# Graph attention on one core: half of a block's first product step one turn later, and the last block's output on VectorE

## The chip, the cores and the metric

One NeuronCore of a Trainium2 chip runs the kernel. The metric is the device time of one execution in microseconds, as the median of several runs. Five engines work side by side and tell each other by semaphores when a result is there: TensorE (PE; its weight loads are listed apart, as PEld), VectorE (DVE), ScalarE (ACT), GpSimd (POOL) and SyncE (SP, which issues transfers).

## The reference

`x` has 8192 rows of 128 numbers, `adj` is 8192 x 8192 with zeros and ones, and `a` holds two vectors of 128.

```python
h = maximum(layernorm(x), 0)
x_tan = arctanh(norm(h)) * h / norm(h)          # norm clipped to [1e-7, 1 - 1e-7]
e = leaky_relu(x_tan @ a[:128] + (x_tan @ a[128:]).T, 0.2)
att = softmax(where(adj > 0, e, -9e15), axis=1)
u = att @ x_tan
u = tanh(norm(u)) * u / norm(u)                  # norm clipped from below to 1e-7
u = where(norm(u) > 0.999, u / norm(u) * 0.999, u)
out = x + u
```

## The kernel before

The rows are taken in 16 blocks of 512 (`NB`, `BLK`; four tiles of 128 rows, `R`). For a block the kernel goes over the 8192 columns in 64 steps of 128 (`ST`). A step's number over the whole run is `g`; `g % 64` is its place in the block.

A step has a mask part and a product part. The mask part (`mask_step`, L830) lets TensorE multiply four 128x128 tiles of the mask with a diagonal matrix into one of five PSUM banks (`mb`). In nine of 16 steps ACT has written a score into the bank before (`score`, L432), and the mask is added; in the others (`D_OF_16`) VectorE adds the score afterwards (`step`, L684, into `t_sb`). ACT then takes the exponential (`exp_step`, L445) into one of four slots of `p_sb`. The product part (`product_step`, L844) multiplies the four 128x128 tiles of `p_sb` with the values `v` (128 columns and one of ones, whose sum is the softmax denominator) and adds them up in PSUM (`acc`). Rows of tiles 0 and 1 are pair 0, rows of tiles 2 and 3 are pair 1. Each product is fp32 and shows as two records, so a step has 8 product records and 4 mask records.

`acc` has three banks. Block b's pairs take banks 2b and 2b + 1, modulo 3 (`bank_of`): pair 0 takes a bank that has long been free, pair 1 the one that pair 0 of the block before has just filled. ACT copies a finished pair to `acc_sb` (`save_acc`, L455), pair 0 after the exponential of the next block's step 2, pair 1 after that of step 3 (`SAVE_AT`). TensorE waits for the copy of pair 0 (`acc_out`) before it multiplies pair 1 of the next block's first step.

The order of TensorE's work is written out by hand at L851: the masks run three steps ahead (`LEAD`), the products one behind (`LAG`). A turn takes two steps: masks g + 3 and g + 4, then products g - 1 and g.

```python
for behind in (g - LAG, g - LAG + 1):
    if 0 <= behind < TOTAL:
        product_step(behind)
```

A step's last product posts `pv_ok`. ACT's exponential of step g waits for `pv_ok` of step g - 4, since they share a slot of `p_sb`. Score g + 4 stands behind exponential g in ACT's order (`AHEAD`), and mask part g waits for score g, where ACT makes it.

The output of a finished block is worked out in pieces between the steps of the next one. GpSimd adds the term for rows without neighbours (`empties`, L349, L352), divides by the denominator and squares (`weighted`, L357, L360), makes three Newton steps for the inverse root (`root`, L366 to L372) and scales and adds x (`finish`, L379, L381). VectorE takes the reciprocal, sums the squares, makes the root's first guess, clips the norm and forms the gain (L689 to L715); ACT takes the tanh (L460). SP stores `ob` (`store`, L277) in one transfer of 256 KB and loads the next x rows into `xb`. VectorE has other work between its steps: row maxima (L627) and masks (L638).

For the last block there is no next one. The same functions run one behind the other after the last product: `save_acc` on ACT (L518), `empties` to `finish` on GpSimd (L408 to L411), `fin_den` to `fin_gain` on VectorE (L766 to L771), and one store on SP.

Of the kernel before, what the change touches and what calls it, by code (L numbers as in the profile page):

```python
# [5 lines left out]
ALU = mybir.AluOpType  # L6
ACT = mybir.ActivationFunctionType
AX_X = mybir.AxisListType.X
F32 = mybir.dt.float32
BF16 = mybir.dt.bfloat16  # L10
I32 = mybir.dt.int32
# [5 lines left out]
def gat_kernel(nc: bass.Bass, x: bass.AP, adj: bass.AP, att: bass.AP, out: bass.AP,  # L17
# [50 lines left out]
    with ExitStack() as ctx:  # L68
# [133 lines left out]
        def bank_of(b, pair):  # L202

            return (2 * b + pair) % 3 * 512
# [31 lines left out]
        def _(sp):  # L236
# [34 lines left out]
            def load_x(b):  # L271
                sp.dma_start(xb[:, :, :], rows(x, b)).then_inc(xb_in, 16)
# [9 lines left out]
            for b in range(3, NB):  # L282
                store(b - 3)
                load_x(b - 2)
                scores(b)
            for b in range(NB - 3, NB):
                store(b)
                if b + 1 < NB:
                    load_x(b + 1)
            sp.wait_ge(out_ok, 16 * NB)  # L290


        @block.gpsimd
        def _(pool):
# [49 lines left out]
            def empties(done):  # L344

                pool.wait_ge(flag_ok, done)
                if done == 1:
                    pool.wait_ge(mu_out, 1)
                chain(G.tensor_tensor(fm[:, :, :], over_tiles(musum[:, :]), over_rows(flag[:, (done - 1) % 2, :], DV),  # L349
                                      ALU.mult))  # L350
                pool.wait_ge(acc_out, 2 * done)
                G.tensor_tensor(acc_sb[:, :, :], acc_sb[:, :, :], fm[:, :, :], ALU.add).then_inc(acc_ok, 1)  # L352

            def weighted(done):

                pool.wait_ge(rden_ok, done)
                G.tensor_tensor(vb[:, :, :], acc_sb[:, :, 0:D], over_rows(fs[:, 0, :], D), ALU.mult  # L357
                                ).then_inc(vb_ok, 1)
                pool.wait_ge(vb_ok, done + 1)
                G.tensor_tensor(sq[:, :, :], vb[:, :, :], vb[:, :, :], ALU.mult).then_inc(sq_ok, 1)  # L360
# [29 lines left out]
            for b in range(NB):  # L390
# [14 lines left out]
                if b + 1 < NB:  # L405
                    diagonals(b + 1)
                load(item + 22, 2)
            empties(NB)  # L408
            weighted(NB)
            root(NB)  # L410
            finish(NB)  # L411


        @block.scalar
        def _(act):
# [99 lines left out]
                    score(g)  # L515
            for b in range(NB):
                act_block(b)
            for pair in range(2):  # L518
                save_acc(NB - 1, pair)
            tanh(NB)  # L520


# [1 line left out]
        def _(dve):  # L524
# [238 lines left out]
            V.tensor_copy(musum[:, :], mu_ps).then_inc(mu_out, 1)  # L763
            for b in range(NB):
                dve_block(b)
            fin_den(NB)  # L766
            fin_squares(NB)
            for stage in range(2):
                fin_seed(NB, stage)
            fin_norm(NB)  # L770
            fin_gain(NB)  # L771


        @block.tensor
        def _(pe):
# [57 lines left out]
                                    start=(is_d(g) and r == 0), stop=True, skip_group_check=True)  # L833
                last.then_inc(masked if is_d(g) else summed, 1)

            def product_step(g):
                b, j = g // ST, g % ST
                pe.wait_ge(exp_ok, g + 1)
                for pair in range(2):
                    if j == 0 and b > 0:  # L840
                        pe.wait_ge(acc_out, 2 * b - 2 + pair)
                    for r in (2 * pair, 2 * pair + 1):
                        c = bank_of(b, pair) + r % 2 * DV
                        last = T.matmul(acc[:, c:c + DV], p_sb[:, g % 4, r * P:(r + 1) * P], v[:, j, :],  # L844
                                        start=(j == 0 and r % 2 == 0), stop=True, skip_group_check=True)
                    if pair == 0 and j == ST - 1:
                        last.then_inc(first_ok, 1)
                last.then_inc(pv_ok, 1)

            TOTAL = NB * ST  # L850
            for g in range(LEAD):  # L851
# [1 line left out]
            for g in range(0, TOTAL + LAG, 2):  # L853

                for ahead in (g + LEAD, g + LEAD + 1):
                    if ahead < TOTAL:
                        mask_step(ahead)
                for behind in (g - LAG, g - LAG + 1):
                    if 0 <= behind < TOTAL:
                        product_step(behind)  # L860


# [20 lines left out]
```

## Time and profile before

| | |
|---|---|
| median of three runs | 1322.21 us (1321.93 to 1323.14) |
| profiled execution, its own time | 1324.15 us |
| its span (first to last instruction) | 1322.4 us |
| TensorE busy | 1249.2 us, 94% of the span |
| TensorE weight loads busy | 1232.4 us, 93% |
| VectorE busy | 1100.1 us, 83% |
| ACT busy | 1091.5 us, 83% |
| GpSimd busy | 593.4 us, 45% |

The span goes from the program's first instruction to its last; the execution's own time has some work around it. A busy TensorE is not one at its peak, since the ends of its records are modelled. The wait of an engine that sets no end costs nothing; what counts is which wait ends last in a stretch.

### The profile page before, as it was taken

The page shows a single profiled execution, that of the slowest core. Times are in us where ns is not written, and L with a number is a line of the kernel's source. Part 1 is how long each engine was busy: PE and PEld are TensorE (multiplying, and loading weights), DVE is VectorE, ACT ScalarE, POOL GpSimd, SP SyncE. Part 2 cuts the span into 40 slices and gives each one's busy share as a digit, 9 for nine tenths or more (in the row PEclk, how much of TensorE's full clock was granted, in tenths as well). Part 3 has the DMA queues.
Part 4 walks back from the last instruction along what each step waited for, and adds up shares of the span by engine and source line. Part 5 has one row for each costly group of instructions (what it writes and reads, how often), then busy time and mean ns, then how long its engine had stood idle before and what let it go on. Part 6 is the DMA issues. An engine that isn't in the chain of part 4 may idle for free.

```text
span 1322.4 us, 31963 instructions
## 1 busy us (share of the span) xinstructions
PE 1249.2 (94%) x12626; PEld 1232.4 (93%) x12626; DVE 1100.1 (83%) x1514; ACT 1091.5 (83%) x1773; POOL 593.4 (45%) x605
## 2 busy tenths in 40 slices
PE   7756999999999999999999999999999999999995
PEld 6745999999999999999999999999999999999995
DVE  8688989888888899888989899888989889888331
ACT  6684888888888888888888888888888878888884
POOL 1112035546455455546455455546455455535112
PEclk9967999999999999999999999999999999999998
DMA  8396664856747574865747574865747575762000
GB/s 191 77 245 129 117 112 89 167 114 117 145 84 153 103 148 95 160 121 112 145 89 153 102 149 94 161 120 110 145 91 152 98 151 97 150 130 50 1 17 9
DMA packets 65559, 155.21 MB, mean 117 GB/s; under 512 B 5440, under 2 KB 30080, under 8 KB 65408
## 3 DMA queue, kind: packets, MB, share of 16 engines
q0 software_dynamic: 36864, 134.23, 54.0%
q1 hardware_dynamic: 28544, 18.93, 5.2%
q8 instruction: 99, 1.62, 0.5%
q14 instruction: 52, 0.43, 0.1%
HBM read 283.12 MB, written 4.24 MB: 217 GB/s over the span
## 4 chain that ended last, share of the span: by engine, by line
PE 53%; DMA 13%; POOL 13%; DVE 11%; issue 8%; ACT 2%; DVEq 0%; SPq 0%; POOLq 0%; ACTq 0%
PE acc L844 42%; DMA adj_sb<-in_adj_dram 12%; PE mb L830 10%; DVE junk L627 4%; POOL fs L369 3%; POOL fs L371 3%; POOL fs L370 3%; DVE t_sb L684 2%; POOL fs L368 2%; POOL adj_sb L330 1%; DVE s_sb L638 1%; POOL fs L366 1%; DVE ob L563 1%; DVE bns L540 1%; ACT mb L432 1%
## 5 line engine op out<-in xcount | busy, mean ns | idle before, releaser
L844 PE MATMUL acc<-v,p_sb 128*128 128x129 f32 x8192 | 1029.8, 279 | 1.5 <-ACT acc_sb L455 1.1
L844 PEld LDWEIGHTS acc<-v,p_sb 128*128 128x128 f32 x8192 | 957.5, 192 | 2.8 <-ACT acc_sb L455 2.0
L627 DVE CUSTOM_DVE_ANT_0 junk<-s_sb,brow 128x2048 bf16<-128x2048 bf16 x248 | 576.3, 2324 | 9.6 <-DMA brow<-b_rows_dram 9.6
L684 DVE SCALAR_TENSOR_TENSOR t_sb<-a8row,nb,mb 128x512 f32<-128x512 f32 x448 | 332.1, 741 | 147.5 <-PE mb L830 147.5
L445 ACT ACTIVATE p_sb<-mb,pbias 128x512 f32<-128x512 f32 x576 | 386.3, 678 | 63.3 <-PE acc L844 61.1
L445 ACT ACTIVATE p_sb<-t_sb,bias 128x512 f32<-128x512 f32 x448 | 322.0, 719 | 120.9 <-DVE t_sb L684 102.0
L432 ACT ACTIVATE mb<-a8row,rbias 128x512 f32<-128x512 f32 x576 | 391.8, 680 | 0.0
L830 PE MATMUL mb<-diag,s_sb 128*128 128x128 bf16 x4096 | 318.6, 220 | 26.1 <-ACT mb L432 15.3
L830 PEld LDWEIGHTS mb<-diag,s_sb 128*128 128x128 bf16 x4096 | 273.7, 98 | 37.6 <-ACT mb L432 20.1
L330 POOL DMA_DIRECT2D adj_sb<-in_adj_dram x256 | 150.0, 595 | 182.1 <-DVE s_sb L638 128.7
L638 DVE TENSOR_SCALAR s_sb<-adj_sb 128x4096 bf16<-128x4096 bf16 x120 | 152.3, 1270 | 32.8 <-issue 19.0
L379 POOL TENSOR_TENSOR ob<-vb,fs 128x512 f32<-128x512 f32 x16 | 44.3, 2767 | 118.8 <-DVE fs L715 118.8
L352 POOL TENSOR_TENSOR acc_sb<-acc_sb,fm 128x516 f32<-128x516 f32 x16 | 43.7, 2728 | 102.4 <-ACT acc_sb L455 102.4
L341 POOL TENSOR_TENSOR diag<-identb,rs 128x512 bf16<-128x512 bf16 x16 | 45.2, 2824 | 70.2 <-DVE rs L677 70.2
L366 POOL TENSOR_TENSOR fs<-fs,con 128x4 f32<-128x4 f32 x16 | 15.8, 988 | 130.5 <-DVE fs L702 130.5
L357 POOL TENSOR_TENSOR vb<-acc_sb,fs 128x512 f32<-128x512 f32 x16 | 29.0, 1814 | 67.5 <-DVE fs L689 67.5
L381 POOL TENSOR_TENSOR ob<-ob,xb 128x512 f32<-128x512 f32 x16 | 47.4, 2960 | 1.3
L360 POOL TENSOR_TENSOR sq<-vb 128x512 f32<-128x512 f32 x16 | 43.6, 2727 | 1.3
L813 PE MATMUL mb<-v,ones 128*128 128x129 f32 x128 | 24.5, 363 | 18.8 <-ACT v L512 12.6
L813 PEld LDWEIGHTS mb<-v,ones 128*128 128x128 f32 x128 | 22.0, 263 | 21.4 <-ACT v L512 14.8
L369 POOL TENSOR_TENSOR fs<-fs 128x4 f32<-128x4 f32 x48 | 38.1, 793 | 3.8
L371 POOL TENSOR_TENSOR fs<-fs 128x4 f32<-128x4 f32 x48 | 38.0, 791 | 3.8
(107 smaller groups left out, 412.1 us busy)
## 6 DMA issues: line engine op xcount, KB each, us to landing
adj_sb<-in_adj_dram POOLq DMA_DIRECT2D x256, 512.0 KB, 7.7
v<-in_x_dram SPq DMA_DIRECT2D x8, 512.0 KB, 7.3
a8row<-a_rows_dram SPq DMA_DIRECT2D x16, 256.0 KB, 7.8
xb<-in_x_dram SPq DMA_DIRECT2D x16, 256.0 KB, 4.0
out_dram<-ob SPq DMA_DIRECT2D x16, 256.0 KB, 2.5
brow<-b_rows_dram SPq DMA_DIRECT2D x4, 512.0 KB, 12.4
avec<-in_att_dram SPq DMA_DIRECT2D x2, 0.5 KB, 3.6
a_rows_dram<-tr_a SPq DMA_DIRECT2D x1, 32.0 KB, 10.0
```

The source lines that it names most:

```text
L330: G.dma_start(adj_sb[:, r * QW:(r + 1) * QW], adj[b * BLK + r * P:b * BLK + (r + 1) * P, k * QW:(k + 1) * QW]).then_inc(adj_in[r], 16)
L369: chain(G.tensor_tensor(w, w, fs[:, 1, :], ALU.mult))
L371: chain(G.tensor_tensor(y, y, w, ALU.mult))
L381: G.tensor_tensor(ob[:, :, :], ob[:, :, :], xb[:, :, :], ALU.add).then_inc(ob_ok, 1)
L432: nc.scalar.activation(mb[g % BANKS][:, :], a8row[:, b % 2 * BLK:b % 2 * BLK + BLK], ACT.Relu, bias=rbias[:, j:j + 1]).then_inc(score_ok, 1)
L445: nc.scalar.activation(p_sb[:, g % 4, :], source, ACT.Exp, bias=offset).then_inc(exp_ok, 1)
L627: V.tensor_tensor_reduce(product, mask_at(item // R, r), brow[:, k * QW:(k + 1) * QW], 1.0, -1.0, ALU.mult, ALU.max, pm[:, r, k:k + 1]).th ...
L638: V.tensor_scalar(mask_at(item // R, r, 2), adj_sb[:, r * QW:(r + 2) * QW], 1.0, None, ALU.min).then_inc(signs, 1)
L684: V.scalar_tensor_tensor(t_sb[:, d % 3, :], a8row[:, b % 2 * BLK:b % 2 * BLK + BLK], nb8[:, j:j + 1], mb[g % BANKS][:, :], ALU.max, ALU.ad ...
L813: last = T.matmul(mu_ps, ones[:, :], v[:, t, :], start=(t == 0), stop=(t == NT - 1))
L830: last = T.matmul(mb[g % BANKS][:, r * P:(r + 1) * P], mask_at(g // SQ, r)[:, j % SQ * P:(j % SQ + 1) * P], diag[:, b % 2 * BLK + r * P:b ...
L844: last = T.matmul(acc[:, c:c + DV], p_sb[:, g % 4, r * P:(r + 1) * P], v[:, j, :], start=(j == 0 and r % 2 == 0), stop=True, skip_group_ch ...
```

## The change

There are two edits. On TensorE, the first step of each block multiplies only pair 0 in its own turn. Pair 1 of that step comes one turn later, behind that turn's masks and ahead of its two products; `pv_ok` of the step is posted there. On the other engines, the last block's output goes to VectorE: it adds the term for empty rows straight out of PSUM, row tile by row tile, goes through the division, squares, sum, root, clip and gain, and writes `ob` row tile by row tile. ACT keeps the tanh, GpSimd has no part in the last block, and SP stores it in two transfers of 128 KB, each as soon as its two row tiles are done. The root's three Newton steps have three instructions each in place of four.

```diff
@@ -283,11 +283,15 @@
                 store(b - 3)
                 load_x(b - 2)
                 scores(b)
-            for b in range(NB - 3, NB):
+            for b in range(NB - 3, NB - 1):
                 store(b)
-                if b + 1 < NB:
-                    load_x(b + 1)
-            sp.wait_ge(out_ok, 16 * NB)
+                load_x(b + 1)
+            for pair in range(2):
+                sp.wait_ge(ob_ok, NB + pair)
+                rows_of = slice((NB - 1) * BLK + 2 * pair * P, (NB - 1) * BLK + (2 * pair + 2) * P)
+                sp.dma_start(out[rows_of, :].rearrange("(r p) d -> p r d", p=P), ob[:, 2 * pair:2 * pair + 2, :]
+                             ).then_inc(out_ok, 16)
+            sp.wait_ge(out_ok, 16 * (NB + 1))
 
 
         @block.gpsimd
@@ -405,10 +409,6 @@
                 if b + 1 < NB:
                     diagonals(b + 1)
                 load(item + 22, 2)
-            empties(NB)
-            weighted(NB)
-            root(NB)
-            finish(NB)
 
 
         @block.scalar
@@ -515,8 +515,6 @@
                     score(g)
             for b in range(NB):
                 act_block(b)
-            for pair in range(2):
-                save_acc(NB - 1, pair)
             tanh(NB)
 
 
@@ -763,12 +761,44 @@
             V.tensor_copy(musum[:, :], mu_ps).then_inc(mu_out, 1)
             for b in range(NB):
                 dve_block(b)
-            fin_den(NB)
-            fin_squares(NB)
-            for stage in range(2):
-                fin_seed(NB, stage)
-            fin_norm(NB)
+
+            b = NB - 1
+            dve.wait_ge(ob_ok, b)
+            for pair in range(2):
+                if pair == 0:
+                    dve.wait_ge(first_ok, NB)
+                else:
+                    dve.wait_ge(pv_ok, NB * ST)
+                for r in (2 * pair, 2 * pair + 1):
+                    c = bank_of(b, pair) + r % 2 * DV
+                    last = V.scalar_tensor_tensor(acc_sb[:, r, :], musum[:, :], flag[:, b % 2, r:r + 1],
+                                                  acc[:, c:c + DV], ALU.mult, ALU.add)
+            after(counted(last))
+            after(counted(V.reciprocal(fs[:, 0, :], acc_sb[:, :, D])))
+            after(counted(V.tensor_tensor(vb[:, :, :], acc_sb[:, :, 0:D],
+                                          fs[:, 0, :].unsqueeze(2).broadcast_to([P, R, D]), ALU.mult)))
+            after(counted(V.tensor_tensor(sq[:, :, :], vb[:, :, :], vb[:, :, :], ALU.mult)))
+            after(counted(V.tensor_reduce(fs[:, 11, :], sq[:, :, :], AX_X, ALU.add)))
+            after(counted(V.tensor_scalar(x2, fs[:, 11, :], TINY, None, ALU.max)))
+            after(counted(V.tensor_scalar(y.bitcast(I32), x2.bitcast(I32), -0.5, float(ROOT_MAGIC),
+                                          ALU.mult, ALU.add)))
+            w = fs[:, 3, :]
+            for k in range(3):
+                after(counted(V.tensor_tensor(w, y, y, ALU.mult)))
+                after(counted(V.scalar_tensor_tensor(w, w, -0.5, x2, ALU.mult, ALU.mult)))
+                after(counted(V.scalar_tensor_tensor(y, w, 1.5, y, ALU.add, ALU.mult)))
+            after(counted(V.tensor_tensor(fs[:, 5, :], x2, y, ALU.mult)))
+            V.tensor_scalar(fs[:, 6, :], fs[:, 5, :], EPS, None, ALU.max).then_inc(tanh_in, 1)
+            V.tensor_scalar(fs[:, 8, :], y, 1.0 / EPS, None, ALU.min).then_inc(inv_ok, 1)
             fin_gain(NB)
+            dve.wait_ge(gain_ok, NB)
+            dve.wait_ge(xb_in, 16 * NB)
+            dve.wait_ge(out_ok, 16 * b)
+            for r in range(R):
+                last = V.scalar_tensor_tensor(ob[:, r, :], vb[:, r, :], fs[:, 10, r:r + 1], xb[:, r, :],
+                                              ALU.mult, ALU.add)
+                if r % 2 == 1:
+                    last.then_inc(ob_ok, 1)
 
 
         @block.tensor
@@ -833,10 +863,10 @@
                                     start=(is_d(g) and r == 0), stop=True, skip_group_check=True)
                 last.then_inc(masked if is_d(g) else summed, 1)
 
-            def product_step(g):
+            def product_step(g, pairs=(0, 1)):
                 b, j = g // ST, g % ST
                 pe.wait_ge(exp_ok, g + 1)
-                for pair in range(2):
+                for pair in pairs:
                     if j == 0 and b > 0:
                         pe.wait_ge(acc_out, 2 * b - 2 + pair)
                     for r in (2 * pair, 2 * pair + 1):
@@ -845,7 +875,8 @@
                                         start=(j == 0 and r % 2 == 0), stop=True, skip_group_check=True)
                     if pair == 0 and j == ST - 1:
                         last.then_inc(first_ok, 1)
-                last.then_inc(pv_ok, 1)
+                if 1 in pairs:
+                    last.then_inc(pv_ok, 1)
 
             TOTAL = NB * ST
             for g in range(LEAD):
@@ -855,9 +886,12 @@
                 for ahead in (g + LEAD, g + LEAD + 1):
                     if ahead < TOTAL:
                         mask_step(ahead)
+
+                if g > 0 and (g - LAG - 1) % ST == 0:
+                    product_step(g - LAG - 1, (1,))
                 for behind in (g - LAG, g - LAG + 1):
                     if 0 <= behind < TOTAL:
-                        product_step(behind)
+                        product_step(behind, (0,) if behind % ST == 0 else (0, 1))
 
 
 # ---- launch: one core; inputs and outputs as the reference has them ----
```

TensorE's order at the start of the third block (b = 2), before. A row is one matmul or several alike; in brackets stands the semaphore it waits for. L830 is a mask part, L844 a product part.

```order
L844 MATMUL acc<-v,p_sb 128x129 [waits exp_ok]
L844 MATMUL acc<-v,p_sb 128x129 x3
L844 MATMUL acc<-v,p_sb 128x129 [waits acc_out,exp_ok]
L844 MATMUL acc<-v,p_sb 128x129
L844 MATMUL acc<-v,p_sb 128x129 [waits acc_out]
L844 MATMUL acc<-v,p_sb 128x129
L830 MATMUL mb<-diag,s_sb 128x128 [waits score_ok]
L830 MATMUL mb<-diag,s_sb 128x128 x3
L830 MATMUL mb<-diag,s_sb 128x128 [waits exp_ok]
L830 MATMUL mb<-diag,s_sb 128x128 x3
```

The same place in the change, where L860 is a mask part and L874 a product part.

```order
L874 MATMUL acc<-v,p_sb 128x129 [waits exp_ok]
L874 MATMUL acc<-v,p_sb 128x129 x3
L874 MATMUL acc<-v,p_sb 128x129 [waits acc_out,exp_ok]
L874 MATMUL acc<-v,p_sb 128x129
L860 MATMUL mb<-diag,s_sb 128x128 [waits score_ok]
L860 MATMUL mb<-diag,s_sb 128x128 x3
L860 MATMUL mb<-diag,s_sb 128x128 [waits exp_ok]
L860 MATMUL mb<-diag,s_sb 128x128 x3
L874 MATMUL acc<-v,p_sb 128x129 [waits acc_out,exp_ok]
L874 MATMUL acc<-v,p_sb 128x129
L874 MATMUL acc<-v,p_sb 128x129 [waits exp_ok]
L874 MATMUL acc<-v,p_sb 128x129 x3
```

The two products of pair 1 with their wait on `acc_out` went behind the next turn's eight mask products.

VectorE's order behind its last step of the loop, before: the first row is the end of the loop, the others are the last block's output.

```order
L684 SCALAR_TENSOR_TENSOR t_sb<-a8row,nb,mb 128x512 x7
L689 RECIPROCAL fs<-acc_sb 128x4
L695 TENSOR_REDUCE fs<-sq 128x4
L700 TENSOR_SCALAR fs<-fs 128x4
L702 TENSOR_SCALAR fs<-fs 128x4
L708 TENSOR_SCALAR fs<-fs 128x4
L709 TENSOR_SCALAR fs<-fs 128x4
L715 SCALAR_TENSOR_TENSOR fs<-fs 128x4
```

The same place in the change. The three rows L787 to L789 come three times in all, then L790 to L792 and L713, and last L798.

```order
L682 SCALAR_TENSOR_TENSOR t_sb<-a8row,nb,mb 128x512 x7
L774 SCALAR_TENSOR_TENSOR acc_sb<-musum,flag,acc 128x129 x4
L777 RECIPROCAL fs<-acc_sb 128x4
L778 TENSOR_TENSOR vb<-acc_sb,fs 128x512
L780 TENSOR_TENSOR sq<-vb 128x512
L781 TENSOR_REDUCE fs<-sq 128x4
L782 TENSOR_SCALAR fs<-fs 128x4
L783 TENSOR_SCALAR fs<-fs 128x4
L787 TENSOR_TENSOR fs<-fs 128x4
L788 SCALAR_TENSOR_TENSOR fs<-fs 128x4
L789 SCALAR_TENSOR_TENSOR fs<-fs 128x4
```

VectorE now holds the wide products and the root that stood on GpSimd.

## Rows read from the trace of the kernel before

**Rows 1.** Busy us by stretch, main part and tail (columns: PE, PEld, DVE, ACT, POOL, PEclk, DMA share, GB/s)

```profile
1233.00:1306.00 73.00, 73.00 (x764) 72.62 (x763) 20.50 (x33) 62.28 (x100) 9.47 (x20) 1.00 0.03 9
...
1306.70:1322.40 15.70, 0.01 (x1) 0.00 (x0) 1.61 (x7) 0.59 (x2) 8.43 (x19) 0.65 0.06 17
```

**Rows 2.** The chain that ended last, one turn (columns: start us, us, what)

```profile
1201.14 0.45 PE mb L830 x8
1201.58 1.84 PE acc L844 x16
```

**Rows 3.** Waits between 178 and 1306 us (columns: total us, times, longest us)

```profile
PEld mb L830 <- ACT mb L432: 16.1, 27, 1.1
...
PEld acc L844 <- ACT acc_sb L455: 2.0, 5, 0.7
```

**Rows 4.** Timeline at the start of block 14 (columns: start us, us, instruction, [idle before])

```profile
1158.99 0.61 PE L830 MATMUL mb<-diag,s_sb 128*128 128x128 bf16 x8
...
1160.49 0.72 ACT L445 ACTIVATE p_sb<-t_sb,bias 128x512 f32<-128x512 f32 x1 [0.86 <-DVE t_sb L684]
1161.12 0.36 ACT L455 ACTIVATE acc_sb<-acc 128x258 f32<-128x258 f32 x1
...
1161.54 0.71 PE L844 MATMUL acc<-v,p_sb 128*128 128x129 f32 x4 [0.54 <-ACT acc_sb L455]
...
1165.78 0.67 ACT L432 ACTIVATE mb<-a8row,rbias 128x512 f32<-128x512 f32 x1
...
1166.66 0.55 PE L830 MATMUL mb<-diag,s_sb 128*128 128x128 bf16 x7
```

**Rows 5.** Timeline at the start of block 5, second turn

```profile
490.58 0.61 PE L830 MATMUL mb<-diag,s_sb 128*128 128x128 bf16 x8
...
491.42 0.72 ACT L445 ACTIVATE p_sb<-t_sb,bias 128x512 f32<-128x512 f32 x1
...
492.03 0.69 ACT L432 ACTIVATE mb<-a8row,rbias 128x512 f32<-128x512 f32 x1
...
492.87 0.61 PE L830 MATMUL mb<-diag,s_sb 128*128 128x128 bf16 x8
```

**Rows 6.** Timeline of the tail

```profile
1306.30 0.83 ACT L455 ACTIVATE acc_sb<-acc 128x258 f32<-128x258 f32 x2 [2.38 <-PE acc L844]
...
1311.03 0.69 DVE L695 TENSOR_REDUCE fs<-sq 128x4 f32<-128x512 f32 x1 [2.27 <-POOL sq L360]
1311.75 0.17 DVE L700 TENSOR_SCALAR fs<-fs 128x4 f32<-128x4 f32 x1
1311.95 0.17 DVE L702 TENSOR_SCALAR fs<-fs 128x4 int32<-128x4 int32 x1
...
1316.03 0.17 DVE L708 TENSOR_SCALAR fs<-fs 128x4 f32<-128x4 f32 x1 [3.91 <-POOL fs L372]
...
1316.47 0.16 DVE L715 SCALAR_TENSOR_TENSOR fs<-fs 128x4 f32<-128x4 f32 x1 [0.20 <-ACT fs L460]
...
1319.12 0.38 SPq L277 DMA_DIRECT2D out_dram<-ob  x1
```

**Rows 7.** VectorE's groups by shape (behind the bar: busy us, mean ns of one)

```profile
L684 DVE SCALAR_TENSOR_TENSOR t_sb<-a8row,nb,mb 128x512 f32<-128x512 f32 x448 | 332.1, 741 | 147.5 <-PE mb L830 147.5
...
L598 DVE SCALAR_TENSOR_TENSOR a<-acc,st 128x64 f32<-128x64 f32 x1 | 0.2, 225 | 3.8 <-PE acc L793 3.8
```

**Rows 8.** Timeline of VectorE, two instructions behind each other

```profile
1215.74 1.40 DVE L684 SCALAR_TENSOR_TENSOR t_sb<-a8row,nb,mb 128x512 f32<-128x512 f32 x2
```

**Rows 9.** Instructions of the program's end (columns: ns least/median/most, first to last start us)

```profile
L68 POOLq DRAIN  x1: 4324/4324/4324, 1317.8 to 1317.8; - x1
...
L68 SPq DRAIN  x1: 7/7/7, 1321.6 to 1321.6; - x1
```

**Rows 10.** DMA between 1319.1 and 1322.4 us: busy tenths in 40 slices, then us to landing

```profile
DMA  0000000000029999999999610000000000000000
...
out_dram<-ob SPq DMA_DIRECT2D x1, 256.0 KB, 2.3
```

## The prediction

> **What bounds the kernel now.** I read four views in this order. First the busy time by stretches [rows 1]. From 1233 to 1306 us TensorE is busy all 73.00 us at a granted clock of 1.00, its full level, while the other engines have room. From 1306.7 to the end at 1322.4 it does nothing: 15.7 us in which GpSimd is busy 8.43 us and VectorE 1.61. So there are two places to gain: waits of TensorE in the main part, and the tail behind it.
>
> Second the chain of waits [rows 2]. A turn of the loop is eight mask multiplications, 0.45 us, and sixteen product records, 1.84 us: 2.29 us in all, 0.115 us a product record. The chain goes from turn to turn without a gap, so a wait of TensorE that goes away is gone from the end.
>
> Third, who waits for whom between 178 and 1306 us [rows 3]. The weight loads that stand ahead of the products wait 2.0 us in total, in 5 places, at most 0.7 us, for ACT's copy of the last block's sums (L455). That is all the first part of the change can remove. The 16.1 us on ACT's scores (L432) are another wait that it does not touch.
>
> Fourth the timeline of the tail [rows 6]. The last copy of the sums begins at 1306.75 us (0.38, one copy, before the end of the pair's 0.83 from 1306.30), and the store of the finished block is issued at 1319.12. Between lies one dependent chain, on GpSimd for the most part.
>
> **Part 1, tiles 2 and 3 (pair 1) one turn late.** In block 14 [rows 4] the turn begins at 1158.99. Masks (0.45) and twelve records (1.38) would let the second pair start at 1160.82; it starts at 1161.54, behind ACT's copy of 1161.12 to 1161.48. The copy is late since ACT's exponential before it had waited 0.86 us for VectorE. In the change TensorE issues the next turn's masks at 1160.82 and wants the second pair at 1161.27. The copy still ends after that, so 0.45 us can come back there, not 0.72. A second limit lies two turns on: score 10 ends at 1166.45 (1165.78 + 0.67) and the mask multiplication that needs it starts at 1166.88 (half of the 0.45 behind 1166.66). It is 0.43 us ahead, some 0.38 with 0.05 for the signal, and VectorE, not TensorE, sets that score. So I take 0.38 for each of the two long waits. The waits of the five places sum to 2.0; the two long ones are 0.7 and 0.6, which leaves 0.7 for the three short ones, and those vanish: 0.7 + 0.38 + 0.38 = 1.5 us. Bounds: all 2.0 us, or nothing.
>
> What it could cost: the release of the p_sb slot of a block's first step comes later, and ACT's exponential 4 waits for that. In block 5, which has no wait [rows 5], the next turn begins at 490.58; in the change 0.46 us (four records) earlier, at 490.12. Masks to 490.57, then the four moved records, 0.71 us by the row of block 14, to 491.28. ACT starts the exponential at 491.42 as it is, busy until then. So it costs nothing, with 0.14 us to spare there and 0.32 us more at mask 8 (score 8 ends at 492.72, its mask multiplication starts at 493.09, less the 0.05). In block 0 the same move lies before any sums exist to be copied; the waits of that stretch are VectorE's on loads, and I cost it at nothing. The product of a block's step 1 finishes when it did before: the turn holds the four records more that the turn ahead lost.
>
> **Part 2, the last block.** GpSimd's last work, ACT's two copies and most hops between engines go; VectorE's 7 instructions of the tail become 27. I walk them from the same starting point.
> - Four pieces of 128x129 out of PSUM. A 128x64 one takes 0.225 us and a 128x512 one 0.741 [rows 7], so 129 wide is about 0.30 (estimate, by proportion). Two behind each other begin 0.66 us apart where one takes 0.74 [rows 8]: 0.08 overlap, so 0.22 apart. Tiles 0 and 1 run from 1306.30, where ACT copied the first half; tiles 2 and 3 from 1306.75 to 1307.27.
> - Reciprocal, at a small step's 0.17 with 0.03 for the wait [rows 6]: 1307.47. Weighted rows and their squares, two wide products: no such VectorE row exists; between 0.69 us (the reduction of the same width) and 0.741 I take 0.74, as both read two tensors, with 0.03 each: 1309.01. The reduction runs to 1309.73.
> - The two small steps behind it begin 0.72 and 0.92 us after the reduction began and the next could begin at 1.12 (0.20 a step): 1310.16. Then nine steps of the root and one product, ten at 0.20 in place of GpSimd's fourteen: 1312.16. Each waits for the one before it, so none overlap.
> - From the clipped norm to the gain 0.60 us (1316.03 to 1316.63), as before with ACT's tanh in between: 1312.76.
> - Four pieces of 128x128 at 0.22 apart, 0.30 the last: two done at 1313.31, four at 1313.75. No copy or addition of GpSimd stands behind them.
> - SP issues 0.02 us later: 1313.33 and 1313.77, the second 5.35 us ahead of 1319.12.
> - The landing. The one store of 256 KB lands 2.3 us after its issue; its data move from about 0.92 to 1.95 us after it [rows 10], 1.03 us, with 0.34 behind. A half moves 0.52 us. The first half's data end at 1314.77, the second's at 1315.29, and it lands at 1315.63, against 1321.42.
> - The end. SP's drain begins 0.19 us behind the landing, at 1321.60, but GpSimd's drain ends only at 1322.12 (1317.80 + 4.32) and the span 0.24 us later [rows 9]. GpSimd's own completion is the last thing, not the store. In the change GpSimd has nothing to do for the last block and is through with the block before. So the span ends 0.19 + 0.24 us behind the landing, at 1316.06, instead of 1322.36: 6.3 us less. If the 0.52 us of that drain stay, it is 5.8.
>
> [...] The row gives 1.03 us of movement and 1.26 us around it, of which the second half shares the 0.92 ahead with the first. [...]
>
> **Sum.** 1.5 + 6.3 = 7.8 us. The profiled execution took 1324.15 us (span 1322.4 and 1.8 around it), so it would take 1316.4. The median of the three runs shown is 1322.21, 1.9 below it; the tail and the turns are in both, so I subtract from the median: 1314.4 us.
>
> **The rivals.**
> - The wait moves and does not go. VectorE is late at a block's start; if TensorE comes sooner, it waits at score 8 or 10 for as long. For: the 0.38 us above is a margin of one trace. Against: the three short waits are below it. Part 1 is zero: 1315.9.
> - The narrow pieces are dear. If eight pieces cost 0.74 us each and do not overlap, tiles 0 and 1 end at 1307.78, and the three other pairs cost 1.48: tiles 2 and 3 end 2.0 us later, the last four 2.0 more. 1318.4. Against: the 128x64 row at 0.225.
> - The halves serialize, for as long as a store's fixed time is not shared: 1.26 + 0.52 us from the second issue gives 1315.55, about my landing; with the whole 2.3 us kept the second half lands at 1316.07 and the time is 1314.8. [...]
> - Slower: the p_sb slot is released late. If the release of a block's first step showed only with the end of that turn's products, 1.84 us later, exponential 4, score 8 and mask 8 would wait in each of 15 blocks: 15 x (1.84 - 0.46) = 20.7 us, less 6.3, so 1336.6. It decides from 0.46 us of delay on, and outweighs the tail from 0.88 (15 x 0.42 = 6.3). Against: the release stands on the four moved records themselves, and the order of the program has them ahead of the turn's other products. A delay near 0.88 would give no change; that is also the case in which the tail's chain gains far less than its rows say.
>
> **How the numbers follow.** Forecast 0.60; the wait moves 0.19; narrow pieces dear, wholly or in part, 0.07; the halves serialize 0.07; no change 0.04; slower 0.03. A measurement of this kernel tells some 0.2%, 2.6 us, from no change. All cases but the last two lie beyond it: faster 0.93, same 0.04, slower 0.03. The range: with all 2.0 us of part 1 and pieces at the 128x64 price (some 0.4 less on the path) the time is 1313.5; the waits of part 1 may be longer in the unprofiled runs than in this profile, so 1312.0. At the other end stand no part 1 and half the dear pieces: 1317.8.
>
> **What would show it.** In the changed profile no wait of the weight loads for the copy (L455 or its new line) over 0.3 us, and none new of over 0.1 us at masks 8 or 10 of a block's start; turns of 2.29 us at block starts; the last product to the second store's issue in about 7.0 us; steps of 0.20 us in the root; GpSimd's drain over before 1300 us; the end 0.43 us behind the landing. I am wrong on part 1 if the waits on ACT's scores grow by what the copy's lose, and on part 2 if the pieces take over 0.5 us or the second half lands over 2 us behind its issue.

## The result, and the profile after

| | before | changed |
|---|---|---|
| median, side by side on one chip | 1323.14 us (1321.93 to 1325.49, 7 runs) | 1318.97 us (1317.61 to 1320.21, 7 runs) |
| ratio | | 0.9964, 95% interval 0.9953 to 0.9976 |
| span of the profiled execution | 1322.4 us | 1317.1 us |
| end of the last product to end of span | 15.64 us | 9.63 us |

The kernel got faster, by 4.8 us by the ratio (0.0036 of 1323) and by 4.2 by the medians, where 7.8 was forecast; 1318.97 lies above the range of 1312.0 to 1317.8. In the new line numbers L860 is a mask part, L874 a product part, L682 VectorE's score step, L636 a mask made by VectorE, L334 a load of GpSimd.

First the busy time by stretch, in the columns of [rows 1], main part and tail of the changed kernel.

```profile
1235.00:1303.00 68.00, 68.00 (x715) 67.62 (x714) 20.10 (x33) 59.86 (x97) 8.50 (x19) 1.00 0.03 9
1307.48:1317.11 9.63, 0.00 (x0) 0.00 (x0) 6.54 (x27) 0.20 (x1) 0.00 (x0) 0.65 0.09 27
```

The main part is as full as before. The tail went from 15.7 to 9.63 us, and its work is VectorE's now: 6.54 us in 27 instructions, GpSimd none. The timeline of that tail, to be held against [rows 6]:

```profile
1307.14 1.12 DVE L774 SCALAR_TENSOR_TENSOR acc_sb<-musum,flag,acc 128x129 f32<-128x129 f32 x4 [5.68 <-PE acc L874]
1308.30 0.18 DVE L777 RECIPROCAL fs<-acc_sb 128x4 f32<-128x4 f32 x1
1308.51 0.69 DVE L778 TENSOR_TENSOR vb<-acc_sb,fs 128x512 f32<-128x512 f32 x1
...
1311.09 0.16 DVE L787 TENSOR_TENSOR fs<-fs 128x4 f32<-128x4 f32 x1
1311.29 0.16 DVE L788 SCALAR_TENSOR_TENSOR fs<-fs 128x4 f32<-128x4 f32 x1
...
1313.50 0.16 DVE L713 SCALAR_TENSOR_TENSOR fs<-fs 128x4 f32<-128x4 f32 x1 [0.20 <-ACT fs L460]
1313.70 1.14 DVE L798 SCALAR_TENSOR_TENSOR ob<-vb,fs,xb 128x128 f32<-128x128 f32 x4
1314.34 0.90 SPq L292 DMA_DIRECT2D out_dram<-ob  x2
```

The wide products take 0.69 us, the root's steps follow each other at 0.20, and each group of four pieces takes 1.12 or 1.14. The stores, in the DMA view from 1314.3 to 1317.2 us (busy tenths in 40 slices, then us to landing), and the drains, as in [rows 9 and 10]:

```profile
DMA  0000000000000599999568989872000000000000
...
out_dram<-ob SPq DMA_DIRECT2D x2, 128.0 KB, 1.8
```

```profile
L68 POOLq DRAIN  x1: 4336/4336/4336, 1284.4 to 1284.4; - x1
...
L68 SPq DRAIN  x1: 7/7/7, 1316.9 to 1316.9; - x1
```

GpSimd's drain is over at 1288.7, and SP's is the last one, 0.2 us ahead of the end. So the tail did what was forecast: 6.01 us less.

The rest of the sum is in the main part. The waits of the weight loads between 178 and 1303 us, as in [rows 3]:

```profile
PEld mb L860 <- ACT mb L432: 18.2, 29, 1.1
PEld acc L874 <- ACT p_sb L445: 1.5, 2, 0.9
```

The moved products wait for ACT's copy and for its exponential at once, and the row names the exponential; these waits fell from 2.0 us in five places to 1.5 in two, and those on ACT's scores grew from 16.1 in 27 places to 18.2 in 29. To see where, I took each turn's length less 2.287 us, the usual turn's, in blocks 1 to 15 (worked out from the starts of the mask loads in the trace). This difference is called the excess. The four records that the change moves from turn 0 to turn 1 cancel in the sum over turns 0 to 3. Summed by place in the block:

| excess over blocks 1 to 15, us | turns 0 to 3 | turns 21 to 25 | turn 26 | turn 27 | all turns |
|---|---|---|---|---|---|
| before | 2.63 | 0.04 | 8.55 | 7.59 | 18.99 |
| changed | 1.71 | 0.90 | 9.76 | 7.58 | 20.13 |

A block's start gained 0.92 us. Turns 21 to 26 lost 2.07, and 1.21 of these in block 14 alone, the last block in which masks are still loaded (0.18 before, 1.39 after); the other 0.86 us are spread over blocks 1 to 13. Sum: -6.01 + 1.14 = -4.9 us, which is the ratio's -4.8. The 7.6 us in turn 27 and the 8.6 in turn 26 were there before, 1.0 to 1.6 us in each of blocks 1 to 13; [rows 3] had them as the 16.1 us that I set aside.

### The profile page after: what moved, and what is told of

It reads as the page before. It is cut to its first block, busy times and chain, and to the rows that moved or that the text cites. A ratio compares the mean times of both kernels' runs of the same rounds, so it can differ in the third digit from the quotient of the medians.

```text
span 1317.1 us, 31975 instructions
## 1 busy us (share of the span) xinstructions
PE 1247.8 (95%) x12626; PEld 1231.0 (93%) x12626; DVE 1105.5 (84%) x1534; ACT 1090.4 (83%) x1771; POOL 584.1 (44%) x585
## 4 chain that ended last, share of the span: by engine, by line
PE 49%; POOL 15%; DMA 14%; DVE 11%; issue 10%; ACT 2%; DVEq 0%; ACTq 0%; POOLq 0%
PE acc L874 39%; DMA adj_sb<-in_adj_dram 12%; PE mb L860 10%; DVE junk L625 4%; POOL fs L373 3%; POOL fs L375 3%; POOL fs L374 3%; DVE t_sb L682 2%; POOL adj_sb L334 2%; POOL fs L372 2%; POOL fs L370 1%; DVE s_sb L636 1%; DVE bns L538 1%; DVE ob L561 1%; ACT mb L432 1%
## 5 line engine op out<-in xcount | busy, mean ns | idle before, releaser
L874 PE MATMUL acc<-v,p_sb 128*128 128x129 f32 x8192 | 1027.9, 279 | 1.5 <-ACT acc_sb L455 1.2
L874 PEld LDWEIGHTS acc<-v,p_sb 128*128 128x128 f32 x8192 | 956.8, 192 | 2.1 <-ACT p_sb L445 2.1
L682 DVE SCALAR_TENSOR_TENSOR t_sb<-a8row,nb,mb 128x512 f32<-128x512 f32 x448 | 332.2, 742 | 146.1 <-PE mb L860 146.1
L860 PE MATMUL mb<-diag,s_sb 128*128 128x128 bf16 x4096 | 318.6, 220 | 28.4 <-ACT mb L432 17.4
L860 PEld LDWEIGHTS mb<-diag,s_sb 128*128 128x128 bf16 x4096 | 273.2, 98 | 40.6 <-ACT mb L432 22.8
L334 POOL DMA_DIRECT2D adj_sb<-in_adj_dram x256 | 149.9, 593 | 181.7 <-DVE s_sb L636 128.9
L636 DVE TENSOR_SCALAR s_sb<-adj_sb 128x4096 bf16<-128x4096 bf16 x120 | 152.5, 1271 | 35.1 <-issue 21.7
```

The source lines that it names most:

```text
L334: G.dma_start(adj_sb[:, r * QW:(r + 1) * QW], adj[b * BLK + r * P:b * BLK + (r + 1) * P, k * QW:(k + 1) * QW]).then_inc(adj_in[r], 16)
L636: V.tensor_scalar(mask_at(item // R, r, 2), adj_sb[:, r * QW:(r + 2) * QW], 1.0, None, ALU.min).then_inc(signs, 1)
L682: V.scalar_tensor_tensor(t_sb[:, d % 3, :], a8row[:, b % 2 * BLK:b % 2 * BLK + BLK], nb8[:, j:j + 1], mb[g % BANKS][:, :], ALU.max, ALU.ad ...
L860: last = T.matmul(mb[g % BANKS][:, r * P:(r + 1) * P], mask_at(g // SQ, r)[:, j % SQ * P:(j % SQ + 1) * P], diag[:, b % 2 * BLK + r * P:b ...
```

## What block 14 shows

The weight loads of the changed kernel's block 14, the two places with a wait:

```profile
1212.64 0.45 PEld L860 LDWEIGHTS mb<-diag,s_sb 128*128 128x128 bf16 x8 [0.70 <-ACT mb L432]
...
1220.42 0.23 PEld L860 LDWEIGHTS mb<-diag,s_sb 128*128 128x128 bf16 x4 [0.70 <-ACT mb L432]
```

In the kernel that has the tail's change alone (below), the second place reads `0.20` and the first has no wait. One step upstream stands VectorE's mask of the last two loads, first of the changed kernel, then of the tail alone:

```profile
1209.37 1.23 DVE L636 TENSOR_SCALAR s_sb<-adj_sb 128x4096 bf16<-128x4096 bf16 x1 [2.51 <-issue]
1210.51 0.74 DVE L682 SCALAR_TENSOR_TENSOR t_sb<-a8row,nb,mb 128x512 f32<-128x512 f32 x1
```

```profile
1207.91 1.23 DVE L636 TENSOR_SCALAR s_sb<-adj_sb 128x4096 bf16<-128x4096 bf16 x1 [1.32 <-issue]
1209.05 0.74 DVE L682 SCALAR_TENSOR_TENSOR t_sb<-a8row,nb,mb 128x512 f32<-128x512 f32 x1
```

VectorE stands idle 1.19 us longer and every score step behind it is later; "issue" here means that the profile gives no releaser, and the releaser is the load, which lands 0.08 us ahead of each of the two masks. Two loads of 512 KB are issued at that place (columns of the source view: ns least/median/most, first and last start; then us to landing). Changed kernel, then the tail alone:

```profile
L334 POOL DMA_DIRECT2D adj_sb<-in_adj_dram x2: 537/554/570, 1200.6 to 1201.2; - x2
...
DMA to landing us min/median/max: 5.0/6.6/8.1
```

```profile
L334 POOL DMA_DIRECT2D adj_sb<-in_adj_dram x2: 535/551/567, 1200.3 to 1200.9; - x2
...
DMA to landing us min/median/max: 5.1/6.0/6.9
```

The first load lands after 5.0 and 5.1 us, the second after 8.1 in one kernel and 6.9 in the other. The DMA view over 2.2 us from 6.05 us behind the second issue on (a digit is 0.055 us), changed kernel and tail alone:

```profile
DMA  9900130000000000500000000000000000000000
...
q0 software_dynamic: 22, 0.02, 7.0%
q8 instruction: 1, 0.02, 2.5%
```

```profile
DMA  9904040090000000000000000000000000000000
...
q0 software_dynamic: 25, 0.04, 9.6%
q8 instruction: 1, 0.02, 2.7%
```

Queue 8 brings instructions, in packets of 16 KB (1.64 MB in the 100 of one of the kernels below). By the packet records the one here runs from 6.06 to 6.96 us behind the issue in the changed kernel. All of the load's packets were done by 6.65 except one of 4 KB, which starts at 6.94, as the fetch ends, and its closing one at 7.31. In the tail alone the fetch runs from 6.51 to 7.47 and the load's last packet is through at 6.68. That gave a theory: a fetch that starts while the last load still has packets to move holds one of them up. The deferral (pair 1 one turn late) would come into it by altering TensorE's instruction stream and its timing, so that a fetch falls at another moment of the turn.

## The experiments

Eight kernels ran, four and four; the four of a group ran on one chip, beside the kernel before. Times and ratios are of 4 to 11 executions of each; excess, landings and fetches are of the one that was profiled. Where products are added, nobody reads them. The first four came before the theory of the fetch: the theory then was that VectorE's and GpSimd's chain gives the saved time back later in the block; its rival, that it doesn't.

**The changed kernel once more**, with no edit.

> The changed kernel once more, for its spread beside the two halves. Theory A (the time that TensorE saves at a block's start is lost again later in the block, in its waits for ACT's scores near turns 22 and 26, since a chain through VectorE, GpSimd and the loads sets those): 4 to 6 us faster than the kernel before, no better than the tail half alone. Theory B (TensorE sets the pace, the saving of 1 to 2 us is real, and the first comparison met a bad draw of load times): 7 to 8 us faster, 1 to 2 us better than the tail half alone.

Measured: 1318.16 us, ratio 0.9960 (0.9947 to 0.9972). All excess 20.02 us, block 14 at turns 21 to 25 and at turn 26: 0.96 + 0.70, the last load landing after 8.40 us. The result repeats, block 14 with it. Here all the data of the load were through 6.62 us behind the issue; only its closing packet, of 4 bytes, starts at 7.29, as the fetch (6.37 to 7.31) ends.

**The tail alone.** TensorE's order as before, with `product_step(behind)` for both pairs.

```diff
-                if g > 0 and (g - LAG - 1) % ST == 0:
-                    product_step(g - LAG - 1, (1,))
...
-                        product_step(behind, (0,) if behind % ST == 0 else (0, 1))
+                        product_step(behind)
```

> Part 2 alone: the product parts stand as in the kernel before, the last block's output is on VectorE. Both theories: 6.0 us faster (1323.1 to 1317.1), the 15.64 us from the last product to the end become about 9.6. Theory A: as fast as both parts together or up to 1.5 us faster. Theory B: 1 to 2 us slower than both parts together.

Measured: 1318.29 us, ratio 0.9960 (0.9948 to 0.9973), the changed kernel's to the digit. Tail 9.63 us; excess 19.25. All of the gain is the tail's.

**The deferral alone.** The kernel before with the changed `product_step` and loop, and the old tail.

```diff
+                if g > 0 and (g - LAG - 1) % ST == 0:
+                    product_step(g - LAG - 1, (1,))
...
-                        product_step(behind)
+                        product_step(behind, (0,) if behind % ST == 0 else (0, 1))
```

> Part 1 alone: pair 1 of a block's first step one turn late, the last block's output as before. Theory A: between no change and 1.8 us slower; the waits at block starts fall from 2.6 us in all to about 1.7 or less, and those at turns 22 and 26 grow by as much. Theory B: 1 to 2 us faster, and the waits at turns 22 and 26 stay at 8.6 us in all.

Measured: 1324.94 us, ratio 1.0010 (1.0000 to 1.0019). Excess: 1.09 at turns 0 to 3 (2.63 before), but 0.75 + 0.70 in block 14, its last load landing after 8.20 us; in all 19.22 against 18.99. Again only the closing packet is late: the data are through at 6.52, it starts at 7.00, and the fetch ends at 7.02. So the block starts lose less with the deferral, and the kernel gains nothing.

**More TensorE work at the block starts.** The kernel before with four more product records in the first step of blocks 1 to 15, into PSUM columns that nobody reads, 0.46 us a block.

```diff
+                    if pair == 0 and j == 0 and b > 0:
+                        for r in (0, 1):
+                            c = bank_of(b, 0) + 2 * DV
+                            T.matmul(acc[:, c:c + DV], p_sb[:, g % 4, r * P:(r + 1) * P], v[:, j, :],
+                                     start=False, stop=True, skip_group_check=True)
```

> The kernel before with 4 product records (0.46 us of TensorE) more at the first step of blocks 1 to 15, written into unused PSUM columns that nobody reads: 6.9 us of TensorE work at the very place where part 1 saves. Theory A: the block's later waits shrink by some of it, so the kernel is under 3.5 us slower. Theory B: 6.9 us slower, less what the copy's wait at block starts hides (up to 2.6), so 4.3 to 6.9, and the waits at turns 22 to 27 stay at 16 us in all.

Measured: 1333.73 us, ratio 1.0077 (1.0065 to 1.0090), some 10 us slower for 6.9 us of work, which is above both expectations. Nothing was given back: each block starts later by its 0.45 and the load is issued later by as much. Of the excess 5.3 us more than before sit at turns 0 to 3 and 6.3 at turns 21 to 26, 5.6 of these in blocks 5 to 10. There the fetch, which these eight instructions a block move from block to block, starts 5.6, 5.5, 5.1, 5.1, 4.0 and 2.1 us behind the load's issue, and the load lands after 7.7 to 8.0 us; in blocks 1, 2 and 4 it starts at 7.6, 7.2 and 6.7, and the load lands after 6.9 to 7.0. The theory of the chain fell here, and that of the fetch came from it. The next two kernels were made to test it.

**The fetches of the changed kernel moved later.** 118 tiny products into columns that nobody reads, in TensorE's wait of 6.13 us ahead of the column sums, long before the first step.

```diff
+            for _ in range(118):
+                T.matmul(acc[:, 512:528], identb[:, :], identb[:, 0:16], start=True, stop=True, skip_group_check=True)
             pe.wait_ge(v_dve, 1)
```

> The changed kernel with 118 tiny matrix products (236 TensorE instructions, a 16-column product of the identity into PSUM columns that nobody reads) in TensorE's wait of 6.13 us before the column sums, long before the first step. An instruction fetch covers 256 instructions, so 236 more put every later fetch where it would be with 20 fewer: about 0.95 us later. Collision theory (in block 14 an instruction fetch started 6.06, 6.37 and 6.13 us after the last mask load was issued, and held that load up to 8.13, 8.40 and 8.20 us): the fetch of block 14 now starts about 7.0 us after the issue, behind the landing; the load lands after about 6.95 us, and the waits of block 14 at turns 22 and 26 go from 1.39 to 1.66 us back to about 0.2; the time falls by about 1.2 to 1.5 us against the changed kernel, to a ratio near 0.995 of before. Chain theory (VectorE and GpSimd run ahead of or behind TensorE because the wait at the block's start is gone): nothing in the chain changed, block 14 still waits 1.4 to 1.7 us, the ratio stays at 0.996.

Measured: 1317.42 us, ratio 0.9951 (0.9939 to 0.9964), where the changed kernel had 0.9960 and 0.9964. In block 14 the fetch starts 6.56 us behind the issue, not 7.0 as I had worked out, when the load's last packets are about to end (6.65), and holds none up; the load lands after 6.98 us, and turns 22 and 26 wait 0.23 in all. Excess 17.97 us, 2.16 below the changed kernel: 1.16 in turns 21 to 26 of block 14 and 0.93 at block starts. The times alone don't tell the two kernels apart, since their intervals overlap; what the fetch gave back in block 14 is read from the profile.

**The fetches of the tail alone moved earlier.** The same with `range(24)` in the tail alone: 48 instructions, one turn's worth.

> The kernel with the tail's change alone, with 24 of the same tiny products (48 TensorE instructions, one turn's worth) in the same wait before the first step: every later instruction fetch starts about 2.3 us earlier in its turn. In that kernel without them the fetch starts 7.1 to 8.3 us after the issue of a block's last mask load in blocks 1 to 11 and 13, behind the landing after 6.9 to 7.0 us. Collision theory: it now starts at about 4.8 to 6.0, inside the transfer, so the last load lands after 7.7 to 8.4 us in nearly all blocks, the waits at turns 22 and 26 together grow by 0.8 to 1.5 us a block, and the kernel gets 9 to 17 us slower than the tail alone (ratio to before 1.003 to 1.009). Chance theory (block 14's wait differed between kernels by chance or through another cause): no change, ratio 0.996, waits as in the tail alone (19.25 us in blocks 1 to 15).

Measured: 1326.49 us, ratio 1.0018 (1.0010 to 1.0027); 7.7 us slower than the tail alone by the ratios, 9.9 by the spans. The interval lies just below the ratio that I gave; the waits at turns 21 to 26 grew by 11.8 us, 0.84 a block, the low end of what I gave. Block starts lost 2.2 less than in the tail alone, so that the whole excess is 28.87 us against 19.25, 9.62 more. In blocks 1 to 11, 13 and 14 the fetch starts 4.8 to 5.9 us behind the issue, and the last load lands after 7.6 to 8.3 us in each of them. The waits between 178 and 1310 us:

```profile
PEld mb L862 <- ACT mb L432: 28.4, 41, 1.1
```

24 products that compute nothing and hide in a wait cost more than the whole tail had gained. So the moment of the fetch sets these waits. Whether the deferral or chance put the fetch of block 14 where it hit is another question, taken up under what is left open.

**Loads 14 and 15 earlier, with the tail alone.** Both kinds of loss need a load that lands when it is wanted. GpSimd issued the loads of items 14 and 15 behind the root, though their buffer was free before. This kernel issues them behind the first of its three Newton steps.

```diff
-            def root(done):
+            def root(done, early):
...
                     chain(G.tensor_tensor(y, y, w, ALU.mult))
+                    if k == 0:
+                        load(early, 2)
...
-                    root(b)
-                load(item + 14, 4)
+                    root(b, item + 14)
+                load(item + 16 if b > 0 else item + 14, 2 if b > 0 else 4)
```

> The kernel with the tail's change alone, where GpSimd issues the loads of a block's items 14 and 15 after the first of the three root steps and no longer after the last: some 8 to 10 us earlier, since their buffer is free at about the time that the root begins (517.39 us against an issue at 528.14 in block 6). Items 16 and 17 follow the root as before. Theory (the waits at turns 26 and 27 of each block, 17 us in all, come from loads 14 and 15 landing late behind the root): they go, the waits of blocks 1 to 15 fall from 19.25 to about 4 us, and the kernel is 12 to 17 us faster than the tail alone: 1302 to 1306 us, a ratio of 0.984 to 0.988. Rival (VectorE, which makes the mask, is itself late, or the 4 loads collide elsewhere): the waits only move to other turns, and the ratio stays above 0.993.

Measured: 1300.34 us, ratio 0.9822 (0.9809 to 0.9836). Excess 1.01 us, nothing at turns 21 to 27. That is below the range I gave: I had left 4 us of waits. GpSimd's timeline in block 5, where the masks of block 6 are loaded, the tail alone first:

```profile
516.35 1.10 POOL L370 TENSOR_TENSOR fs<-fs,con 128x4 f32<-128x4 f32 x1 [8.08 <-DVE fs L700]
...
525.61 2.23 POOL L375 TENSOR_TENSOR fs<-fs 128x4 f32<-128x4 f32 x1
527.92 0.20 POOL L376 TENSOR_TENSOR fs<-fs 128x4 f32<-128x4 f32 x1
528.14 1.63 POOL L334 DMA_DIRECT2D adj_sb<-in_adj_dram  x3
```

```profile
511.00 1.10 POOL L370 TENSOR_TENSOR fs<-fs,con 128x4 f32<-128x4 f32 x1 [8.09 <-DVE fs L702]
...
515.54 1.10 POOL L334 DMA_DIRECT2D adj_sb<-in_adj_dram  x2 [0.30 <-POOL fs L375]
```

From the root's start the loads are issued 4.5 us later in place of 11.8.

**The same in the changed kernel.**

> The same earlier issue of loads 14 and 15 in the changed kernel, so with rows 2 and 3 of a block's first step one turn late. If the deferral's gain of about 1 us at the blocks' starts was only eaten by the last load's landing 1.2 to 1.5 us later, and the load's landing no longer counts here, this kernel is about 1 us faster than the one without the deferral beside it (a ratio lower by 0.0008), and block 14 waits at turns 22 and 26 as little as that one. If the deferral is worth nothing for another reason, the two are equal within 0.3 us or this one is slower.

Measured: 1298.66 us, ratio 0.9814 (0.9800 to 0.9827), the fastest of all. Excess 0.27 us; at turns 0 to 3 it is 0.04, where the kernel without the deferral has 0.77, and block 14 waits nowhere. The last product ends 0.68 us earlier by the spans. The two ratios differ by 0.0008 as expected, but their intervals overlap, so the deferral's own gain of about 0.7 us rests on one profile of each.

The waits and the times agree within 1.5 us. Difference to the kernel before in us, from excess and tail of one profile each, and from the ratio times some 1323.5 us, the kernel before:

| kernel | excess | tail | sum | by the ratio |
|---|---|---|---|---|
| changed | +1.1 | -6.0 | -4.9 | -4.8 |
| tail alone | +0.3 | -6.0 | -5.7 | -5.3 |
| deferral alone | +0.2 | 0.0 | +0.2 | +1.3 |
| more work at block starts | +11.7 | 0.0 | +11.7 | +10.2 |
| changed, fetches later | -1.0 | -6.0 | -7.0 | -6.5 |
| tail alone, fetches earlier | +9.9 | -6.0 | +3.9 | +2.4 |
| tail alone, loads earlier | -18.0 | -6.0 | -24.0 | -23.6 |
| changed, loads earlier | -18.7 | -6.0 | -24.7 | -24.6 |

## Why the prediction was wrong

**Direction and tail: right.** Faster, and the tail alone gives the gain. Part 2 was 6.3 us and measured 6.01. The two wide products took 0.69 for 0.74, the root 0.20 a step, the second half landed 1.84 us behind its issue (forecast 1.86), the end came 0.41 us behind it (0.43), and GpSimd's drain was out of the way. The 0.3 us that lack are the pieces: they begin 0.26 to 0.27 us apart in place of 0.22 and take 0.34 to 0.35 in place of 0.30, twice four of them; so the second store was issued 7.4 us behind the last product and not 7.0. The halves did not serialize: the stores' landings lie 0.50 us apart (1316.20 and 1316.70), as their issues do (0.52). The Trainium skill, DMA: Bandwidth & Descriptors, section "Anatomy of one DMA — SWDGE (gpsimd) path", fits a transfer that GpSimd issues with 2.0 us plus its bytes over 436 GB/s, which makes 2.3 us for 128 KB (estimate from the page). These two were issued by SP, and the second took 1.84 us. The Trainium skill, DMA: Bandwidth & Descriptors, section "Rules for kernel authors", advises against two transfers to disjoint partition halves, since they serialize. The halves here are row tiles, each over all 128 partitions, so that these stores are no test of it.

**Part 1: the step that failed.** The term was 1.5 us, and "a wait of TensorE that goes away is gone from the end". Two things were off. The size: 2.60 us at turns 0 to 3 without the deferral (mean of before and tail alone) became 1.55 with it (mean of changed twice and deferral alone), so 1.05 in place of 1.5. That is rough, as the three with it spread from 1.09 to 1.85 and the one with the fetches later has 0.78. Where the copy is later than the masks that were put in its way, what is left stays. Block 12 of the changed kernel shows it:

```profile
1011.26 0.72 ACT L445 ACTIVATE p_sb<-t_sb,bias 128x512 f32<-128x512 f32 x1 [1.06 <-DVE t_sb L682]
1011.89 0.37 ACT L455 ACTIVATE acc_sb<-acc 128x258 f32<-128x258 f32 x1
...
1012.41 2.47 PE L874 MATMUL acc<-v,p_sb 128*128 128x129 f32 x20 [0.71 <-ACT acc_sb L455]
```

VectorE kept ACT waiting 1.06 us, and TensorE waits 0.71 us behind its masks: my bound of 0.3 for such waits failed. How late VectorE is at a block's start differs from execution to execution, and why it is late was not tried.

The second and larger thing: I costed the move at nothing elsewhere, checking ACT, the p_sb slots and masks 8 and 10. These held: ahead of masks 8 and 10 no weight load waits over 0.05 us in any of the 15 blocks, and turns 4 to 20 have 0.13 us of excess in all of them together, and had 0.14. The sign of being wrong that I had named for part 1 came all the same: the waits on ACT's scores grew by 2.1 us while those of the products lost 0.5, only far from where I had looked. What I did not look at was the last load of block 14. It landed 1.2 to 1.5 us later in each of the three kernels with the deferral, behind an instruction fetch, and took back 1.2 to 1.5 us. Net of part 1: nothing. The nearest rival, a wait that moves and does not go, had the size of part 1 right (zero, 1315.9) and the place wrong.

**The base.** I subtracted from 1322.21. Seven runs of the kernel before gave 1323.14, fifteen in each of the later groups 1323.69 and 1324.11, so 0.9 us of the miss of 4.6 is the base. By the tails and turns 7.8 - 4.9 = 2.9 us more are the change's; the remaining 0.8 is the scatter of medians.

**A reading missed.** [Rows 3] had 16.1 us on ACT's scores, and I passed over them as a wait that the change does not touch. It was the kernel's largest loss, it hung on the landing of loads 14 and 15 in each block, and a change of timing by half an us could touch it.

**Left open.** With the deferral block 14's fetch hit the load in three kernels of three (6.06, 6.37 and 6.13 us behind the issue), without it and with the fetches unmoved it missed in two of two (6.34 and 6.51). That the deferral brings this on is not shown, as the start of the fetch doesn't decide alone: 6.34 did no harm and 6.37 did. Block 0 makes it plainer. There fetches that started 6.17 to 6.50 us behind the issue left the landing at 6.8 to 7.0 in seven kernels, and fetches at 6.39 (tail alone) and 6.62 (changed, once more) put it to 8.4 and 8.6; in the changed kernel's first profile it was 6.35, and no harm. Which DMA engine a packet runs on is not in the records, so whether a fetch in this stretch meets the load's last packets may be chance. What speaks for the deferral is that TensorE's stream is longer with it by one waiting instruction in each of blocks 1 to 15 (30 at L871, 15 at the same line without it). By the shift that 48 instructions made, about 2.3 us, 14 more by block 14 would bring the fetch forward by some 0.7 us (estimate); in the mean it came 0.24 us earlier (6.19 against 6.43).

The held-up packet is not the whole delay either. Without a hit block 14's load lands 0.3 us behind the end of its last packet; in the three hits it took 0.7 to 1.2 us from there. What passes in that time is not in the records.

## What to carry to other kernels

A wait that is taken away is worth its time only if everything that other engines and transfers time against the place keeps some slack: list the waits that are left, the largest first, and ask of each how near its releaser is to being later still. A load that is wanted at the moment it lands turns any small shift, even of the instruction stream, into time; issuing it earlier, as soon as its buffer is free, was worth 18 us here, more than three times the change that was studied. Check what stands ahead of a load in its issuing engine's order: here it was fourteen tiny steps.

## What was not expected of the hardware

Instruction fetches can hold up data: in block 14 a load's last packet started as the fetch ended, in three profiles. A fetch packet of 16 KB took at least 0.88 us and 0.95 in the median of the kernel before, a load's packet of 4 KB 0.32 in the median. The page counts 99 fetches in the kernel before and 100 with 236 more TensorE instructions; 48 more at the start moved the fetches 2.1 to 3.0 us, about a turn, earlier in each of blocks 1 to 8, and 1.5 to 2.2 in the later ones. In all 20 cases in which such a fetch started 2.1 to 5.9 us behind the issue of the last load, the load landed after 7.6 to 8.3 us in place of some 6.9 (block 12, whose two loads are issued 3.1 us apart, is set aside).

GpSimd's tiny steps (128x4) take 0.20 us, or 1.1 to 1.2, or 2.2 us. In the tail alone 70 of 210 are long, and each of these ends within 0.06 us of the end of a VectorE instruction, 42 of a row maximum and 28 of a mask. One of the longest in the kernel with the loads earlier, and VectorE's row maximum beside it:

```profile
520.27 2.22 POOL L374 TENSOR_TENSOR fs<-con,fs 128x4 f32<-128x4 f32 x1
```

```profile
520.15 2.28 DVE L627 CUSTOM_DVE_ANT_0 junk<-s_sb,brow 128x2048 bf16<-128x2048 bf16 x1
```

The step begins 0.12 us behind the row maximum and ends 0.06 us behind it, at 522.49 and 522.43. Such steps stretched the root to 11.8 us in the tail alone and delayed the loads behind it; in block 15, beside which VectorE has no masks and maxima to make, the same fourteen steps take 3.8 us. The Trainium skill, SBUF — State Buffer, section "SBUF: two separate sides", says that VectorE with two inputs in SBUF and GpSimd reading SBUF share a port pair that one holds for its whole instruction while the other is blocked; the two ends that fall together agree with it.
